# A first step in another order, and the softmax probabilities moved inside SBUF by sixteen transfers a batch

### What does this kernel compute?

```python
qkv = x @ c_attn_w + c_attn_b                       # (B, 128, 1536)
k = concat([cond @ uk_w.T + uk_b, k_word]); v = concat([cond @ uv_w.T + uv_b, v_word])
scores = einsum('bhqd,bhkd->bhqk', q, k) / sqrt(32) # causal, and masked
x = x + (softmax(scores) @ v) @ c_proj_w + c_proj_b
w = scale * weight * cond[:, None, :]               # (B, 512, 512)
w = w * rsqrt(sum(w * w, axis=2) + 1e-8)
x = x + (w @ x.reshape(B, 512, 128)).reshape(B, 128, 512)
```

### What does the change do?

The probabilities no longer pass through `p_blocks`. Sixteen transfers of 64 KB for a batch go from `pB` to `pT` inside SBUF, one for each pair of partition quarter and column quarter, where there were one store of 1 MB and four loads of 256 KB. The next turn of blocks into `pB` waits until all sixteen have landed; before, it waited for the store.

In step 0: the queries of pair 0 are made weights' high parts first, and half of them in another bank; the key image rows are folded before the last of the query products; the first score round waits for one half of the query low parts; the value image rows are made as four products side by side after the second round (before: four products of 16 rows after the first) and folded later; the 24 value products are spread over rounds 1 and 2 (before: all in round 1). VectorE works in another order in steps 0 and 1. The products that warm TensorE up are 18 (before: 12).

```diff
-WARM_UP = 12
+WARM_UP = 18
@@ SyncE
-                sp.dma_start(pblocks[b], pB[b][:].rearrange("p j h q -> p j (h q)")).then_inc(p_sent[b], 16)
-
-            def take_p(p, b):
-
-                sp.wait_ge(p_sent[b], p.count(16, 16))
                 if p.k:
                     sp.wait_ge(av_done, p.at(-1).count(2, b + 1))
                 if p.k == 0:
-                    sp.wait_ge(unit_done, VROW + 1)
+                    sp.wait_ge(unit_done, VPART + 1)
                 for j in range(HC):
-                    sp.dma_start(pT[b][HD * j:HD * j + HD].rearrange("a i h q -> a i (h q)"),
-                                 pblocks[b][:, j, :].rearrange("(i a) f -> a i f", i=HC)).then_inc(p_placed[b], 16)
+                    for i in range(HC):
+                        sp.dma_start(pT[b][HD * j:HD * j + HD, i].rearrange("a h q -> a (h q)"),
+                                     pB[b][HD * i:HD * i + HD, j].rearrange("a h q -> a (h q)")).then_inc(p_placed[b], 16)
@@ SyncE, step
                 place_p(p, 0)
                 sp.wait_ge(v_kept, p.count(2, 2))
                 load_vrow(p.at(1))
-                take_p(p, 0)
                 place_p(p, 1)
-                take_p(p, 1)
@@ VectorE, transpose_blocks
                 if b:
-                    dve.wait_ge(p_sent[0], p.count(16, 16))
+                    dve.wait_ge(p_placed[0], p.count(256, 256))
                 elif p.k:
-                    dve.wait_ge(p_sent[1], p.count(16, 0))
+                    dve.wait_ge(p_placed[1], p.count(256, 0))
@@ VectorE, ahead of step 0
             keep_key_image()
-            keep_q_lo(Pair(0), 1)
             dve.wait_ge(k0_image, 1)
             splits_low(k_lo[:, :, :, IMG], kimg[:, :, 0:2], k_hi[:, :, :, IMG]).then_inc(klo_done, 1)
+            keep_q_lo(Pair(0), 1)
@@ VectorE, step 0
+                keep_scores(p, 0)
+                keep_w_lo(2, 0)
+                keep_w_lo(2, 1)
+                row_max(p, 0)
+                keep_scores(p, 1)
+                row_max(p, 1)
+                keep_scores(p, 2)
+                keep_xT_lo(p.at(1))
+                row_max(p, 2)
+                keep_scores(p, 3)
+                invert_sum(p, 0)
+                make_vrow()
+                row_max(p, 3)
                 keep_k_lo(p.at(1), 0)
+                transpose_blocks(p, 0)
                 keep_k_lo(p.at(1), 1)
-                transpose_blocks(p, 0)
@@ VectorE, step 1
+                keep_aT_lo(p.at(-1), 1)
                 keep_stage_lo(l_hi, l_lo, l_stage, l_hi_done, l_lo_done)
-                keep_aT_lo(p.at(-1), 1)
+                first_residual(p.at(-1), 0)
                 transpose_blocks(p, 0)
-                first_residual(p.at(-1), 0)
@@ TensorE, queries of pair 0
+            def first_q():
+
+                p, chunks = Pair(0), [(n, c) for c in (0, 2) for n in range(NC)]
+                pe.wait_ge(w_hi_done, 4)
+                ...
+                three_products(q_columns(p, 1), q_products(1)).then_inc(q_done, 1)
+                project_image(KPART, ukT, uk_loaded)
+                three_products(q_columns(p, 3), q_products(3)[0:2], final=False)
+                fold_rows(KIMG, 1)
+                three_products(q_columns(p, 3), q_products(3)[2:4], first=False).then_inc(q_done, 1)
@@ TensorE, score rounds of step 0
-                    if p.k == 0 and r == 0:
-                        project_image(VROW, uvT, uv_loaded)
                     if p.k == 0 and r == 1:
-                        pe.wait_ge(w_lo_done, 6)
-                    if p.k == 0 and r == 2:
+                        for n in range(2):
+                            pe.wait_ge(w_lo_done, 5 + n)
+                            for _ in range(6):
+                                next(v_steps)
+                        project_image(VPART, uvT, uv_loaded)
+                    if p.k == 0 and r == 3:
+                        fold_value_rows(3)
                         project_k(p.at(1), 0)
-                    if p.k == 0 and r == 3:
-                        pe.wait_ge(unit_kept, 3)
+                        pe.wait_ge(vrow_ready, 2)
                         project_k(p.at(1), 1)
@@ TensorE, project_image, before and after
-                for n in range(NC):
-                    last = nc.tensor.matmul(BANKS[u][0:NB], condT[:, n, 0:NB], uT[:, n, :], start=(n == 0), stop=(n == NC - 1))
+                partial_products(u, condT, lambda n: uT[:, n, :])
@@ TensorE, step 0
-                    scores_and_v(p, (0, 24, 0, 0))
+                    scores_and_v(p, (0, 6, 6, 0))
```

More of the change, by code:

```diff
@@ L77, in build @@
     vrow_dram = nc.dram_tensor("v_rows", [NB, E], F32, kind="Internal").ap()
-    pblocks = [nc.dram_tensor(f"p_blocks{b}", [P, HC, H * HD], F32, kind="Internal").ap() for b in range(2)]
     with ExitStack() as ctx:
@@ L212, in build @@
         blocks_done = sem("blocks_done")
-        p_sent = [sem(f"p_sent{b}") for b in range(2)]
         p_placed = [sem(f"p_placed{b}") for b in range(2)]
@@ L264, in k_columns, with q_columns @@
             return columns(A, c) if c < 2 or p.k == 1 else att[:, 3, 256 * (c - 2):256 * (c - 2) + 256]
-        def q_columns(c):
+        def q_columns(p, c):
+            if p.k == 0 and c >= 2:
+                return B[:, 1, 256 * (c - 2):256 * (c - 2) + 256]
             return columns(att[:, 1:3], c)
@@ L280, in build @@
         ROUNDS = 4
-        KROW, KIMG, VROW, VIMG, DROW, DN = range(6)
-        BANKS = att[:, 0, :], att[:, 0, :], A[:, 1, :], att[:, 0, :], A[:, 1, :], A[:, 1, :]
-        image_rows, partial_rows = cond_st[0:NB, 0], cond_st[:, 0]
+        KPART, KIMG, VPART, VROW, VIMG, DROW, DN = range(7)
+        BANKS = att[:, 0, :], att[:, 0, :], A[:, 1, :], A[:, 1, :], att[:, 0, :], A[:, 1, :], A[:, 1, :]
+        partial_rows = cond_st[:, 0]
         def half_of_heads(half):
@@ L358, in place_p @@
                 if p.k:
-                    sp.wait_ge(p_placed[b], p.count(64, 0))
-                sp.dma_start(pblocks[b], pB[b][:].rearrange("p j h q -> p j (h q)")).then_inc(p_sent[b], 16)
-            def take_p(p, b):
-                sp.wait_ge(p_sent[b], p.count(16, 16))
-                if p.k:
                     sp.wait_ge(av_done, p.at(-1).count(2, b + 1))
                 if p.k == 0:
-                    sp.wait_ge(unit_done, VROW + 1)
+                    sp.wait_ge(unit_done, VPART + 1)
                 for j in range(HC):
-                    sp.dma_start(pT[b][HD * j:HD * j + HD].rearrange("a i h q -> a i (h q)"),
-                                 pblocks[b][:, j, :].rearrange("(i a) f -> a i f", i=HC)).then_inc(p_placed[b], 16)
+                    for i in range(HC):
+                        sp.dma_start(pT[b][HD * j:HD * j + HD, i].rearrange("a h q -> a (h q)"),
+                                     pB[b][HD * i:HD * i + HD, j].rearrange("a h q -> a (h q)")).then_inc(p_placed[b], 16)
             def store(q):
@@ L543, in keep_q_hi @@
                 for c in range(2 * half, 2 * half + 2):
-                    last = nc.scalar.activation(qc_hi[:, c, :], q_columns(c), ACT.Identity, bias=qbias[:, c:c + 1])
+                    last = nc.scalar.activation(qc_hi[:, c, :], q_columns(p, c), ACT.Identity, bias=qbias[:, c:c + 1])
                 last.then_inc(qhi_done, 1)
@@ L610, in keep_partial_rows @@
                 nc.scalar.activation(partial_rows, BANKS[u], ACT.Copy).then_inc(unit_kept, 1)
-            def keep_image_rows(u):
-                act.wait_ge(unit_done, u + 1)
-                nc.scalar.activation(image_rows, BANKS[u][0:NB], ACT.Copy).then_inc(unit_kept, 1)
             for half in range(2):
@@ L625, in _ @@
             keep_q_hi(Pair(0), 0)
-            keep_partial_rows(KROW)
-            keep_q_hi(Pair(0), 1)
+            keep_partial_rows(KPART)
             act.wait_ge(unit_kept, 2)
             nc.scalar.activation(k_hi[:, :, :, IMG], kimg[:, :, 0:2], ACT.Copy).then_inc(k0_image, 1)
+            keep_q_hi(Pair(0), 1)
             keep_w_hi(2, 0)
@@ L644, in step @@
                 if not back:
-                    keep_image_rows(VROW)
+                    keep_partial_rows(VPART)
                 exps(p, 1)
@@ L734, in keep_q_lo @@
                     last = nc.vector.scalar_tensor_tensor(
-                        out=qc_lo[:, c, :], in0=q_columns(c), scalar=qbias[:, c:c + 1],
+                        out=qc_lo[:, c, :], in0=q_columns(p, c), scalar=qbias[:, c:c + 1],
                         in1=qc_hi[:, c, :].bitcast(F32), op0=ALU.add, op1=ALU.subtract)
@@ L867, in make_vrow @@
                 nc.vector.tensor_tensor(vb_bc, vb_bc, uvb_bc, ALU.subtract).then_inc(vrow_ready, 1)
-                dve.wait_ge(unit_kept, 3)
+                dve.wait_ge(unit_done, VROW + 1)
                 dve.wait_ge(vrow_ready, 1)
-                nc.vector.tensor_tensor(vrow_st, vb_bc, image_rows, ALU.subtract).then_inc(vrow_ready, 1)
+                nc.vector.tensor_tensor(vrow_st, vb_bc, BANKS[VROW][0:NB], ALU.subtract).then_inc(vrow_ready, 1)
             for half in range(2):
```

(41 more changed lines are left out.)

### Where does the old version spend its time?

One profiled execution on the slowest core, in us unless ns is written; L12 is line 12 of the kernel. 1 busy time (PEld: TensorE's weight loads), 2 busy tenths in 40 slices (PEclk: granted clock), 3 DMA queues, 4 the chain that ended last, 5 costly groups with the idle time before them and its releaser, 6 DMA issues.

```text
span 333.9 us, 7861 instructions; the slowest of 8 cores (328.3 to 333.9 us)
## 1 busy us (share of the span) xinstructions
PE 305.7 (92%) x2916; PEld 264.4 (79%) x2916; DVE 267.0 (80%) x847; ACT 181.4 (54%) x700; POOL 130.1 (39%) x119
## 2 busy tenths in 40 slices
PE   5988998995989999999999999999999996986996
PEld 5972896794887889887988899788979795774786
DVE  0736799998679987899689986998789874998563
ACT  3636589595173954197319932695349521755320
POOL 2000055227294419422860559053915191166000
PEclk9895999997899999999999999999999996999999
DMA  6888573954796939682697669574868287700103
GB/s 193 265 277 215 196 120 149 205 155 101 248 182 186 237 113 214 188 222 90 196 248 127 206 175 252 115 234 129 176 177 230 69 214 182 171 0 1 65 0 128
DMA packets 22902, 55.50 MB, mean 166 GB/s; under 512 B 2336, under 2 KB 5280, under 8 KB 20688
## 3 DMA queue, kind: packets, MB, share of 16 engines
q1 hardware_dynamic: 22864, 55.00, 61.6%
HBM read 36.09 MB, written 18.91 MB: 165 GB/s over the span
## 4 chain that ended last, share of the span: by engine, by line
PE 38%; DVE 37%; DMA 15%; issue 5%; ACT 3%; SPq 1%; DVEq 0%
DVE S L765 16%; DVE S L754 7%; DMA pT<-in_uvT 5%; DMA p_blocks<-pB 4%; DMA pT<-p_blocks 4%; PE B L1037 4%; PE att L1037 4%; PE att L1039 4%; PE att L1038 4%; PE A L1037 3%; PE B L1038 3%; PE B L1039 3%; PE A L1039 3%; PE A L1038 3%; DVE v L743 2%
## 5 line engine op out<-in xcount | busy, mean ns | idle before, releaser
L562 ACT ACTIVATE S<-S,nmax 128x129 f32<-128x129 f32 x256 | 99.3, 390 | 63.6 <-DVE nmax L765 63.5
L466 POOL TENSOR_TENSOR S<-S,rz 128x512 f32<-128x512 f32 x62 | 72.1, 1191 | 80.1 <-DVE rz L773 80.1
L765 DVE CUSTOM_DVE_ANT_0 S<-S,maskb 128x129 f32<-128x129 f32 x256 | 77.5, 367 | 3.5 <-issue 0.2
L1037 PE MATMUL att<-xT_hi,w_hi 128*128 128x256 f32 x180 | 51.8, 288 | 0.1
L1038 PE MATMUL att<-xT_lo,w_hi 128*128 128x256 f32 x180 | 50.9, 283 | 0.0
L1039 PE MATMUL att<-xT_hi,w_lo 128*128 128x256 f32 x180 | 50.9, 283 | 0.0
L562 ACT ACTIVATION_READ_ACCUMULATOR S<-S,nmax 128x1 f32 x256 | 47.8, 187 | 0.0
L754 DVE TENSOR_TENSOR S<-att,causal_scale 128x1032 f32<-128x1032 f32 x32 | 39.3, 1228 | 5.6 <-issue 4.5
L1037 PEld LDWEIGHTS att<-xT_hi,w_hi 128*128 128x128 f32 x180 | 34.4, 191 | 2.6 <-issue 2.0
L1038 PEld LDWEIGHTS att<-xT_lo,w_hi 128*128 128x128 f32 x180 | 34.5, 192 | 0.2
L447 POOL TENSOR_TENSOR yx<-xb,ysc 128x512 f32<-128x512 f32 x14 | 14.9, 1067 | 50.4 <-DVE xb L805 50.4
(11 more groups left out here) (151 smaller groups left out, 747.5 us busy)
## 6 DMA issues: line engine op xcount, KB each, us to landing
p_blocks<-pB SPq DMA_DIRECT2D x14, 1024.0 KB, 5.8
pT<-p_blocks SPq DMA_DIRECT2D x56, 256.0 KB, 6.1
xin<-in_x SPq DMA_DIRECT2D x8, 512.0 KB, 8.5
vrow<-v_rows SPq DMA_DIRECT2D x8, 512.0 KB, 7.7
xT<-in_xt SPq DMA_DIRECT2D x7, 512.0 KB, 8.8
out<-xb SPq DMA_DIRECT2D x7, 512.0 KB, 9.5
S<-in_wqkv SPq DMA_DIRECT2D x4, 512.0 KB, 7.8
pT<-in_ukT SPq DMA_DIRECT2D x1, 1024.0 KB, 11.2
```

The costliest lines, as they stand in the source:

```text
L466: nc.gpsimd.tensor_tensor(s, s, rz[:, b, heads].unsqueeze(2).to_broadcast([P, HC, P]), ALU.mult).then_inc(norm_done, 1)
L562: last = nc.scalar.activation(S[b][:, h, :], S[b][:, h, :], ACT.Exp, bias=nmax[:, b, h:h + 1], scale=-1.0, accum_out=zsum[:, b, h:h + 1])
L765: last = nc.vector.tensor_tensor_reduce(out=S[b][:, h, :], in0=S[b][:, h, :], in1=maskb[:, p.slot, b, :], scale=1.0, scalar=HIGHEST, op0=A ...
L1037: nc.tensor.matmul(out_ap, l_h, r_h, start=(first and i == 0), stop=False)
```

### How fast was the old version?

| What | Value |
|---|---|
| time, median of 3 runs | 344.29 us (338.89 to 347.52) |
| the profiled execution | 335.82 us, span of its slowest core 333.9 us |
| span of the eight cores | 328.3 to 333.9 us |
| TensorE matmul busy | 305.7 us (92%) |
| VectorE busy | 267.0 us (80%) |
| ScalarE, GpSimd busy | 181.4 us (54%), 130.1 us (39%) |
| DMA | 55.50 MB, of it HBM read 36.09 MB, written 18.91 MB |
| chain that ended last | PE 38%, DVE 37%, DMA 15%, issue 5%, ACT 3% |

### What was expected?

TensorE, its matmuls busy 92% of the span, was taken as the bound, with VectorE close behind. Gains of 4.5 + 2.5 + 2.5 = 9.5 us, less 1 us, took 8.5 us off 344.3: 336 us, 329 to 343 in 8 of 10 cases.

### Did it help?

Change in run time: +3.6%.

The kernel became slower: 348.88 us (347.48 to 350.70), against 341.59 us for the kernel before over all its runs (335.59 to 347.52); the ratio is 1.0365, with a 95% interval of 1.0302 to 1.0427. In many runs of the kernel before, the cores of one half of the chip have a mean granted clock of some 0.88 and take longer; the ratios leave such runs out, so the kernel before counts with about 336.6 us (348.88 / 1.0365), and the loss is about 12 us.

The account below looks back on a forecast made before the run.

Parts of the forecast that it names:

- The step that failed: Probabilities' route: sixteen issues take 6.9 us plus about 4 us for the last landing, 11 us against 17.2, 6 us less.
- its one rival: Sixteen transfers land later than the five did; second block turns wait on `pB`, 1.5 us in seven steps, 346 us; slower by over 2%: 0.07.
- TensorE as the limit: Whole span: TensorE's matmuls are busy 92%, so time can only come from the start, two probability waits and what those delay.
- Step 0, counted at 4.5 us: Value image product made like the key one gives TensorE some 5.5 us back; VectorE limits what is kept to 4.5 us.
- The waits for the probabilities, counted at 2.5 us each: TensorE waits 4.0 us in step 1 and 3.2 us ahead of the last step; 2.5 us gained from each.
- Traffic: Probabilities' route: 14 MB less written to DRAM and read back frees nothing that is short.
- The 1 us taken off for issues that hold the queue longer: Issuing queue: transfer issues now hold it longer, so 1 us is taken off the summed gain of 9.5 us.

### Why was the prediction wrong?

The forecast was 336 us, 8.5 us faster than before; measured were 348.88 us, 1.0365 of before, some 12 us slower. (The 8.5 us were taken off a median of 344.29 us; from the 336.6 us that the kernel before counts with, they would have given 328.)

**Main cause.** The turned blocks of both batches of a pair share one buffer, and the change made it free late. Before, one store of 1 MB emptied it, a median of 5.8 us from issue to landing. After, the next turn waits for sixteen transfers of 64 KB: the last is issued 9.4 us after the first and lands 2.05 us later. The second batch's turn was due 9.2 us after the end of the first in the steady steps, so it now waits 2.2 to 3.4 us there, and 5.7 us in step 1: 22.4 us in all seven. VectorE takes its work in program order, with the emptying of the scores' banks behind the turn, so TensorE waits too (16.6 us for those banks), and five steps of 35.4 us became 37.8. With the sixteen transfers kept and only a second buffer given to the blocks, the kernel took 333.97 us instead of 348.88, and the steps 35.4 us again. With the probabilities sent through DRAM as before, but the buffer held until the loads had landed, it took 373.65 us, with 40.3 us of this wait. And with the old order of the first steps and the sixteen transfers alone it took 353.83 us, with 23.0 us of it. So it is the release, not the moving inside SBUF and not the new order.

**The step that failed** is the one by which sixteen issues take 6.9 us and the last landing 4, so that "the new way needs 11 us. That is 6 us less" (than the way through DRAM). The 11 us were nearly right, by two errors that cancel: the issues came every 0.63 us, not every 0.43, while the landing took 2.0 us, not 4. But the 11 us were only set against the 17.2 us until the probabilities arrive, where the change is indeed faster. For the buffer they had to be set against the 5.8 us until the store had left. The prediction named a wait on this buffer as its one rival, but only for the case that the sixteen land later than the five transfers did. They landed 5.7 us sooner, and the wait came all the same. It was priced at 1.5 us in each of seven steps and 346 us, with 7% for the slower side; it was 3.2 us a step. The trace of before had what was needed: its second turn began 7.7 us after the first had ended in step 0, and 9.2 us after in step 2, so 11 us meant waits of 3.3 and 1.8 us, in every step and on an engine that TensorE follows. Measured were 3.4 and 2.3.

**TensorE as the limit.** That time "can only come from the start, from the two places where TensorE waits for the probabilities, and from what those hold up" was true for gains and blind for losses. VectorE was busy for 33.76 us of the 40 from 200 to 240 us in the trace of before, so it had 6 us free, but waits of 2.2 to 3.4 us ahead of the turn lengthened the steps by 2.4 us on average: hardly any of it was free there.

**Step 0, counted at 4.5 us.** The image product did fall from 5.64 to 1.06 us, and the first turn came 3.3 us earlier. None of it reached the middle of the kernel, and the late release is not what took it. With the sixteen transfers and a second buffer, where 1.6 us in step 0 is the one wait ahead of a turn, the first turn came 3.0 us earlier than before, the second of that step 1.4 us later, and the second of step 6 at 271.8 us where it had been at 272.0 (medians of eight cores). With the new order alone, and the route through DRAM, that turn came at 275.6 us; TensorE there stood 4.17 us in step 2 for probabilities that were still on their way. So this term was worth nothing by itself. With the sixteen transfers the new order is better than the old one, by 5 us (that turn at 271.8 us against 276.6, both with a second buffer); the old one then waits 5.4 us in step 0, which may be why. What takes the 3 us back is VectorE. From the first scores to the second turn of step 0 it stood still for 2.9 to 6.0 us on the cores of before (median 3.7), and for 4.3 to 6.8 us (median 5.0) with the second buffer; and the new order gives it 1 to 2 us more work in that stretch. The prediction had VectorE as the limit here, but counted 4.5 us where half the cores of before had 3 us of gaps in all.

**The waits for the probabilities, counted at 2.5 us each.** Both nearly vanished (4.00 us to none, and 3.2 us to 1.1), but only one was worth something. In step 1 the product that had waited began at 80.29 us instead of 80.77: TensorE came to it later by nearly as much as it no longer waited. At the end the gain was larger than counted: from the second turn of step 6 to the end the cores took a median of 59.7 us before, 54.2 in the changed kernel and 55.3 with the second buffer. Of these 4 to 5 us the wait accounts for some 1.6 (a median of 2.6 us on the eight cores before, 1.0 in both others), and a higher granted clock goes with the rest: from 262 us to the end it was 0.91 to 0.96 on the eight cores before and 0.97 to 1.00 with the second buffer. The whole gain of the version with the second buffer over the kernel before, some 3 us, lies in this tail.

**Traffic.** That writing and reading 14 MB less in DRAM frees nothing short was not contradicted: with the transfers inside SBUF, the second buffer and the old order of the first steps, the middle steps lasted 35.4 us, exactly as before, and that kernel's cores at a granted clock of 0.94 or more took a median of 331.7 us against 330.1 before. The 1 us taken off for issues that hold the queue longer was not needed there either: with 9.8 to 10.6 us of the queue for a batch, and both buffers, the steps were no longer than before.

The Trainium skill, DMA: Bandwidth & Descriptors, section Issuing engines are not separate DMA queues, says that starting transfers from several engines saves only the sequencer's time, "which is usually small relative to the DMA itself". For a train of small transfers this trace disagrees: one was issued every 0.63 us and landed 2.0 us after its issue, and the sixteenth began 9.4 us after the first against 2.05 us for its own landing, so the measurement decides. Whether two issuing engines would have freed the buffer in time was not tried.

### What carries over to other kernels?

When a transfer is replaced, ask of both its ends: when does the data arrive, and when does the source come free. Here a route that arrives 5.7 us sooner but holds its source 5.7 us longer lost. It will lose wherever the next writer of the source is held up by it and stands in front of work that the busiest engine needs. A wait that vanishes is a gain only if the work behind it starts earlier. For many small transfers from one queue, take the release as roughly the count times the issue interval plus one landing, and compare it with the time from the end of one write of the buffer to the start of the next. Dead space used as a second buffer removed the wait here.

### What did the runs show of the hardware?

- The issue of one of the sixteen 64 KB transfers, 32 partitions on both sides, took SyncE's queue 0.59 us, more than that of a 256 KB load from DRAM, 0.43 us. Sixteen took 10.0 to 11.3 us, so at 1 MB the queue and not the DMA engines set the rate.
- A 64 KB transfer inside SBUF landed a median of 2.0 us after its issue, a 256 KB load 6.1 us, and the 1 MB store to DRAM 5.8 us.
- Packets under 512 B rose from 2336 to 4800, by 2464: that is 16 for each of the 11 transfers that a batch has more, in 14 batches.
- TensorE's gaps went with a lower clock behind them. In the kernel that held the buffer until the loads had landed, a stretch of 10 us with 4.80 us of matmuls was followed by one with a mean granted clock of 0.66, and over the span the same matmuls were busy 323.6 us instead of 309.4 with the new order alone. The Trainium skill, TensorE: Matmul & The Clock Gate, section Part 1: The HAM clock gate, gives an idle TensorE the clock of 1.2 GHz; this trace agrees, with 0.66 right behind this gap and 0.50 behind another.
